# Other orders of the work around the two routings, and spare matrix products on TensorE in the recurrence

### Which function is being tuned?

```python
def moe(x):                       # 2048 rows
    shared = gelu(x @ Wfc_s + bfc_s) @ Wproj_s + bproj_s
    gate = top2(softmax(x @ Wr))  # 2 of 8 experts, normalised
    routed = sum(gate[:, e] * (gelu(x @ Wfc[e] + bfc[e]) @ Wproj[e] + bproj[e]) for e in range(8))
    return shared + routed

def recurrence(x):                # over the 512 tokens of each sequence
    n = layernorm(x) * gamma + beta
    z = sigmoid(n @ Wg.T + bg); c = n @ Wc.T + bc
    h[t] = (1 - z[t]) * h[t - 1] + z[t] * c[t]
    return h + x

x = x + 0.5 * moe(layernorm(x))
x = x + recurrence(layernorm(x))
x = x + 0.5 * moe(layernorm(x))
```

### What does the change do?

The lists of work are put in other orders, a PSUM bank is exchanged, and TensorE gets products whose result is never read (`warm`): 128x128 fp16 weights against 512 fp16 columns, into bank 7. The lists first: GpSimd computes the next group's `ln_rstd` ahead of the first `dispatch` of a group of layer 1. In layer 0 VectorE does `first_stats(3)` ahead of the first `route`, has the peak and the scales of the routed weights (`routed_peak`, `scales(1)`) ahead of the table of tiles, and splits the routed weights between the additions of the shared expert; ScalarE converts these weights between the activations of the third group; TensorE ranks the last group after the first group's shared products.

```diff
 LOGIT_BANKS = ((6, 7, 6, 7), (6, 6, 6, 6))
+GATE_BANKS = (4, 7)
 Y_BANKS = (3, 4)
...
         count_ps = bank(5)[:, E:2 * E]
-        peakT_ps = [bank(b, P) for b in (3, 7)]
-        peak_ps = [bank(b)[:, P:P + 1] for b in (3, 7)]
+        peakT_ps = [bank(b, P) for b in (3, 6)]
+        peak_ps = [bank(b)[:, P:P + 1] for b in (3, 6)]
...
                     ln_rstd(1, 0)
-                dispatch(1, r, 0)
                 if r + 1 < ROUNDS:
                     ln_rstd(1, r + 1)
+                dispatch(1, r, 0)
                 dispatch(1, r, 1)
...
                 act.wait_ge(gates_turned, layer * NB + g + 1)
-                act.copy(gatesT[:, g * T_SEQ:(g + 1) * T_SEQ], bank(7)[0:E + 1, :]).then_inc(gatesT_ready, 1)
+                act.copy(gatesT[:, g * T_SEQ:(g + 1) * T_SEQ], bank(GATE_BANKS[layer])[0:E + 1, :]).then_inc(gatesT_ready, 1)
...
             sh_act(0, 0, 1)
-            tanh_gap(0, 3)
             sh_act(0, 0, 2)
             sh_act(0, 0, 3)
             move_gates(0, 0)
+            sh_act(0, 1, 0)
+            tanh_gap(0, 3)
+            sh_act(0, 1, 1)
+            sh_act(0, 1, 2)
+            sh_act(0, 1, 3)
             move_gates(0, 1)
             for j in range(J):
-                sh_act(0, 1, j)
+                sh_act(0, 2, j)
+                high_weights(j)
             move_gates(0, 2)
             move_gates(0, 3)
             for j in range(J):
-                sh_act(0, 2, j)
-            for j in range(J):
-                high_weights(j)
                 sh_act(0, 3, j)
...
             ln_norm(0, 0)
-            shared_peak()
             first_stats(2)
             ln_norm(0, 1)
+            first_stats(3)
+            shared_peak()
+            route(0, 0)
             spread_peak(0)
-            route(0, 0)
             ln_norm(0, 2)
+            make_gates(0, 0)
             split_shared()
-            first_stats(3)
-            make_gates(0, 0)
-            route(0, 1)
             ln_norm(0, 3)
             low_xT(0, 0)
+            route(0, 1)
             make_gates(0, 1)
             small_weights()
+            low_xT(0, 1)
             route(0, 2)
-            low_xT(0, 1)
             make_gates(0, 2)
+            routed_peak()
+            low_xT(0, 2)
             route(0, 3)
+            spread_peak(1)
             make_gates(0, 3)
-            low_xT(0, 2)
-            tile_table(0)
-            low_xT(0, 3)
-            routed_peak()
-            spread_peak(1)
             scales(1)
             dve.memset(pick[:, 0, 0:1], 0.0).then_inc(scales_ready, 1)
+            low_xT(0, 3)
             sh_add(0, 0)
-            for q in range(NB):
-                low_weights(q)
-            for g in range(1, NB):
-                sh_add(0, g)
+            tile_table(0)
+            low_weights(0)
+            low_weights(1)
+            sh_add(0, 1)
+            low_weights(2)
+            low_weights(3)
+            sh_add(0, 2)
+            sh_add(0, 3)
             routed_tiles(0)
...
                 for t in range(TG):
-                    ins = pe.transpose(bank(7)[0:E + 1, t * P:(t + 1) * P], gates[:, g * TG + t, :], ident[:, :])
+                    ins = pe.transpose(bank(GATE_BANKS[layer])[0:E + 1, t * P:(t + 1) * P], gates[:, g * TG + t, :], ident[:, :])
                 ins.then_inc(gates_turned, 1)
...
+            def warm(n):
+
+                for _ in range(n):
+                    pe.matmul(bank(7), before[:, :], w1f[:, 0:T_SEQ], start=True, stop=True)
+
             def turn_norm(b):
...
             turn_peak(0)
+            rank(0, 0)
             spread_peak(0)
-            rank(0, 0)
             prepare_weights()
...
                 sh_first(0, 0, j)
-            rank(0, 3)
             turn_gates(0, 0)
-            turn_gates(0, 1)
             pe.wait_ge(shared_w2_loaded, 16)
             pe.wait_ge(b2_ready, 1)
             sh_rest(0, 0)
+            turn_peak(1)
+            rank(0, 3)
+            turn_gates(0, 1)
+            spread_peak(1)
+            sh_rest(0, 1)
             turn_gates(0, 2)
             turn_gates(0, 3)
-            sh_rest(0, 1)
-            pe.wait_ge(gatesT_ready, NB)
-            turn_peak(1)
-            spread_peak(1)
             sh_rest(0, 2)
             sh_rest(0, 3)
             routed_tiles(0)
+            warm(48)
             turn_norm(0)
+            warm(5)
             gate_products(0)
+            warm(2)
             turn_norm(1)
+            warm(3)
             gate_products(1)
+            warm(3)
             turn_states(0)
             turn_norm(2)
+            warm(5)
             gate_products(2)
             turn_x(1, 0)
+            warm(4)
             router(1, 0)
             turn_states(1)
+            warm(6)
             rank(1, 0)
             turn_norm(3)
+            warm(5)
             gate_products(3)
             turn_x(1, 1)
+            warm(4)
             router(1, 1)
             turn_states(2)
+            warm(6)
             rank(1, 1)
```

### What does the profiler show before the change?

How to read it: one execution, slowest core, us unless ns; L and a number is a source line. 1 busy time by engine, 2 the same in 40 slices (tenths; PEclk the granted TensorE clock), 3 DMA queues, 4 the chain that set the end, 5 groups by cost and what they waited for, 6 DMA issues and landing times.

```text
span 383.6 us, 8045 instructions
## 1 busy us (share of the span) xinstructions
PE 279.0 (73%) x2275; PEld 226.8 (59%) x2275; DVE 185.6 (48%) x691; ACT 150.8 (39%) x415; POOL 163.7 (43%) x190
## 2 busy tenths in 40 slices
PE   0645898979999999705643415478997999999930
PEld 0433566669999999602321203156786999999930
DVE  4489843514444444248663736343303544444415
ACT  1122544406665555306522121314322666555510
POOL 6127777102444444527106354441600444444430
PEclk9999998798999999955665655659998999999985
DMA  7716951353111111160000101010335311111128
GB/s 210 244 33 180 271 106 50 78 131 93 36 38 36 37 37 36 43 226 0 1 28 28 55 29 56 28 55 8 105 75 128 99 38 36 38 37 36 38 77 285
DMA packets 33379, 30.36 MB, mean 79 GB/s; under 512 B 5037, under 2 KB 27866, under 8 KB 33338
## 3 DMA queue, kind: packets, MB, share of 16 engines
q1 hardware_dynamic: 27712, 20.30, 19.0%
q0 software_dynamic: 4544, 9.38, 7.8%
q10 hardware_dynamic: 1082, 0.16, 0.3%
HBM read 15.31 MB, written 12.42 MB: 72 GB/s over the span
## 4 chain that ended last, share of the span: by engine, by line
PE 58%; DVE 16%; POOL 6%; issue 5%; DMA 5%; SPq 4%; ACT 3%; POOLq 0%; DVEq 0%; ACTq 0%
PE ps L1053 21%; PE ps L934 6%; PE ps L935 6%; PE ps L936 6%; PE ps L1009 5%; POOL sorted L397 3%; PE ps L968 3%; DMA w1raw<-routed 2%; PE ps L1034 2%; PE ps L1010 2%; SPq L308 2%; DVE rows L636 2%; PE ps L1085 2%; DVE bn L621 2%; PE ps L958 1%
## 5 line engine op out<-in xcount | busy, mean ns | idle before, releaser
L405 POOL DMA_INDIRECT routed<-y,xg x78 | 74.7, 958 | 112.6 <-DVE y L785 109.0
L499 ACT ACTIVATE h<-ps,b1T 128x128 f32<-128x128 f32 x312 | 89.1, 369 | 77.1 <-PE ps L936 75.7
L397 POOL DMA_INDIRECT sorted<-rows,slot x64 | 64.4, 1006 | 58.9 <-DVE slot L732 41.3
L1053 PE MATMUL ps<-w,h 128*128 x624 | 88.8, 286 | 0.4
L1053 PEld LDWEIGHTS ps<-w,h 128*128 128x128 f32 x624 | 75.4, 191 | 8.9 <-issue 2.6
L934 PE MATMUL ps<-xgT,w 128*128 128x128 f16 x312 | 59.0, 225 | 0.0
L935 PE MATMUL ps<-xgT,w 128*128 128x128 f16 x312 | 59.0, 224 | 0.0
L936 PE MATMUL ps<-xgT,w 128*128 128x128 f16 x312 | 59.0, 224 | 0.0
L785 DVE TENSOR_SCALAR y<-ps,xg 128x128 f32<-128x128 f32 x78 | 27.4, 351 | 42.3 <-PE ps L1053 42.3
L778 DVE CAST xgT<-ps 128x128 f16<-128x128 f32 x78 | 22.7, 291 | 38.0 <-PE ps L936 34.3
L1009 PEld LDWEIGHTS ps<-w,h_sh 128*128 128x128 f32 x256 | 35.5, 204 | 7.0 <-issue 3.1
(11 more groups left out here) (142 smaller groups left out, 344.8 us busy)
## 6 DMA issues: line engine op xcount, KB each, us to landing
xg<-sorted SPq DMA_DIRECT2D x78, 65.0 KB, 1.9
w1raw<-routed SPq DMA_DIRECT2D x8, 512.0 KB, 5.2
w1raw<-in_L_ffn_Wfc SPq DMA_DIRECT2D x1, 2048.0 KB, 9.3
rows<-rows SPq DMA_DIRECT2D x8, 256.0 KB, 2.7
routed<-y,xg POOLq DMA_INDIRECT x78, 2.3
sorted<-pads SPq DMA_DIRECT2D x16, 65.0 KB
xs<-in_L_attn_x SPq DMA_DIRECT2D x4, 256.0 KB, 4.1
sorted<-rows,slot POOLq DMA_INDIRECT x64
```

What stands on the lines that cost most here:

```text
L397: pool.indirect_dma_start(out=sorted_dram[layer][:, :], out_offset=bass.IndirectOffsetOnAxis(ap=slot[:, r, k, t:t + 1], axis=0), in_=rows[ ...
L405: pool.indirect_dma_start(out=routed_dram[layer][:, :], out_offset=bass.IndirectOffsetOnAxis(ap=xgt_i[:, i, C:C + 1], axis=0), in_=y[:, i ...
L499: ins = act.activation(h[:, i % H_BUFS, at], bank(i % UP_BANKS)[:, at], ACT.Gelu_apprx_tanh, scale=un_reg, bias=b1T[:, ds(e * J + j, 1)])
L1053: ins = pe.matmul(to, h[:, i % H_BUFS, j * P:(j + 1) * P], w2f[:, ds(e * HID + j * C, C)], start=(j == 0), stop=(j == J - 1))
```

### How fast was the old version?

| what | before |
|---|---|
| median of three runs | 383.22 us |
| the profiled execution: time, span | 385.36 us, 383.6 us |
| TensorE matmuls busy | 279.0 us (73%) |
| VectorE, ScalarE, GpSimd busy | 185.6, 150.8, 163.7 us |
| mean granted TensorE clock | 0.86 |

### What was expected?

From about 160 to 292 us a chain of short steps through four engines was taken to set the time, GpSimd's order being the largest term; 18 + 6 + 2 = 26 us off 383.2 gave 357 us, between 349 and 366 us.

### What happened to the run time?

New time over old: 0.934, so faster.

The kernel takes 358.60 us (median of four runs, 355.05 to 359.10) against 383.24 us before: a ratio over all runs of 0.934, with a 95% interval of 0.927 to 0.941. The profiled execution took 358.77 us, with a span of 356.9 us.

What follows compares the result with a forecast made beforehand.

Steps and rivals of the forecast that it cites:

- GpSimd's order: Layer 1: with the reciprocal root ahead of four dispatches, VectorE's three waits of 6.15, 5.95 and 5.95 us go; 18 us.
- the lists of layer 0: Layer 0: weights fed in earlier and first route started earlier, but the peak falls in VectorE's full stretch; 6 us expected.
- the spare products: TensorE: mostly fit into waits and halve some matmuls between 180 and 200 us; net gain 2 us.
- the dispatches would not become the limit: GpSimd, layer 1: dispatches started behind the root still have room, since rounds of some 14 us remain.
- no other wait would take the place: Layer 1 rounds: nothing replaces the removed waits; the next waits, for the turned states, follow at the same distance.
- the third group's shared products at half clock: Layer 0, TensorE: this part runs from 64.73 to 76.12 us, against about 8 us for the first group's.
- an earlier first route: Layer 0: the new order starts the first route earlier; part of the 6 us expected there.
- no engine full until 292 us: Between first expert tiles' end near 160 us and the second ones at 292 us, a chain of short steps sets the time.
- the first 48 do nothing for the first group: TensorE: the first 48 spare products end near 171 us; the clock has fallen again when the first normalised group comes at 176 us.
- The strongest rival: Recurrence gained because TensorE ran at full clock; leaving out the spare products costs about 13 us, to about 372 us.
- The prediction's own way to a slower kernel: Clock stays half: 48 spare products end 5 us late, 43 add 18 us, late layer 0 peak; about 387 us.

### Why was the prediction right?

The forecast was 357 us, a sum of 18 us for GpSimd's order, 6 us for the lists of layer 0 and 2 us net for the spare products; 358.60 us was measured, 24.6 us less than before.

**The main cause is GpSimd's order.** The next group's reciprocal root now runs ahead of the four dispatches that stood in front of it, and the normalisation on VectorE no longer waits about 6 us, three times. With this order alone put into the kernel before, the recurrence (from the first turn of normalised rows to the first second product of the shared expert in layer 1) fell from 79.8 to 62.5 us and the time to 364.91 us; with it alone taken out of the kernel after, the recurrence grew from 60.7 to 77.6 us and the time to 375.10 us. In the first pair 1.2 of the 17.3 us lie ahead of the first of the three waits, at a higher clock, and are not the order's. So it is worth 16 to 17 us with or without the spare products, and 18 us were forecast. That the dispatches would not become the limit held: ahead of the first dispatch of the three groups in question GpSimd still idles for 1.1 to 3.2 us until the slots are known.

**The forecast that no other wait would take the place was off in the last of the three rounds.** From VectorE's sum with the states of the recurrence to the first second product of the shared expert that round went from 18.9 to 15.5 us, 3.4 in place of 6 us. Two gate transposes and a copy between them had lain inside the wait for the root and came onto the chain: the last rows were turned 4.06 us behind the start of their normalisation, where it had been 1.36 us. With these rows turned between the two gate transposes, the same stretch took 12.0 us in one run; 1.7 us of that gain are the order's and 1.8 us a higher clock's.

**The lists of layer 0 were sized right, but half of the reasoning played no part.** Two kernels that differ in these lists alone, with the exchanged bank (both with the early root, neither with spare products), took 364.91 and 359.07 us: 5.8 us, and 6 were forecast. The prediction pointed to the third group's shared products at half clock, 11.4 us long, and to an earlier first route. In the kernel with the old lists and the early root these products ran at full clock and took 8.3 us, and the new lists still gave the 5.8 us; 4.8 us of it were there when the first group's second products began, at 39.05 instead of 43.85 us. The 6 us were not added up from terms, so that they came this close is in part luck. The two profiled executions of before and after show more, 8.9 us at the first turned expert tile; but the kernel with the old lists and the early root reached that tile at 80.61 instead of 84.10 us with the same instructions. Of these 3.5 us, 3.1 us fall between the third and the last group's products, where the clock from 65 to 72 us was 0.53 in the one execution and 1.00 in the other.

**What the spare products gave is not told from nothing.** Without them the time is 359.07 us, 0.5 us more; the intervals, 0.9 and 1.4% wide, tell this neither from nothing nor from the 2 us that were forecast. In the traces they shorten the recurrence by 1.7 us (62.4 to 60.7 us), but the shared expert behind it takes 36.2 instead of 35.0 us. The prediction has no engine full until 292 us, but in the kernel before TensorE is busy for 32.9 of the 35.6 us from 256 us on, so the clock counts there (in the first 5.6 us 25 matmuls began at 0.60 and, without the products, 33 at 0.83); the sum has no term for it. That the products lengthen it is not shown: the traces with them have 34.1 to 36.2 us there, those without 35.0 to 35.6 us. That the first 48 do nothing for the first group held: they end 5.7 us before its turn, which took 1.11 us at half clock as before. In the second round the clock did not set the length: at 0.73 instead of 0.51 it took 13.7 us as without the products.

The strongest rival, a gain by TensorE's clock in the recurrence, is ruled out by the run without the spare products, which lost 1.7 us in the recurrence and 0.5 us in all. That the sum came within 2 us of the time rests on the two order terms, and in part on luck: measured apart, the three pieces come to 22 to 23 us of the 24.6 us. The traced execution of the kernel before ran some 4.7 us longer than the one with the early root alone in stretches that the change of order does not touch, at a lower clock; how much of this is in the medians is open. The prediction's own way to a slower kernel does not quite add up: 5 and 18 us late less the 18 us of the order leave 388 us before any loss in layer 0, where it says 387 us with one.

### What carries over to other kernels?

On an engine that works through one list, look for a short step that is ready early and that another engine waits for, and see what stands in front of it: here one root of 1.0 us behind four dispatches 1.26 us apart cost 6 us a round. When a wait is taken away, list what other engines did during it, because that work can come onto the chain, as two gate transposes did here (2.7 us). Matmuls that only hold the clock should be judged by the time of the whole kernel, not by the clock: here they raised the mean granted clock from 0.88 to 0.92 and the time stayed within the noise (359.07 and 358.60 us).

### What did the runs show of the hardware?

The clock after a short gap can fall in one execution and stay in another. In layer 0 of the kernel before, TensorE idles for about 1.1 us ahead of the third group's products; the same instructions followed at different clocks in two kernels with the same lists there. Windows of the kernel before, then of the one with the early root alone, from 65 to 72 us (length, busy us and count for TensorE matmuls, weight loads, VectorE, ScalarE and GpSimd, then the granted clock, DMA share and GB/s):

```profile
65.00:72.00 7.00, 7.00 (x26) 5.08 (x26) 3.82 (x3) 3.68 (x5) 3.41 (x3) 0.53 0.15 46
```

```profile
65.00:72.00 7.00, 7.00 (x46) 5.24 (x44) 5.08 (x5) 5.89 (x7) 3.15 (x2) 1.00 0.15 43
```

26 matmuls began in the first, 46 in the second, at a granted clock of 0.53 and 1.00. So a term read from one execution, like the 8.9 us of layer 0, can hold some 3 us that are not the change's. What decides between the two, no run here shows.

A product of 512 fp16 columns followed the one before after 0.43 us at half clock and after 0.22 us at full clock. The Trainium skill, "TensorE: Matmul & The Clock Gate", section "Wait — 56ns, not 53.3ns?", gives 426.7 and 215.7 ns for this; the trace agrees (10.52 us for 48).
